# Graph attention: the weighting of four of a chunk's thirteen pairs of tiles moves to the scalar engine

### What does this kernel compute?

```python
xl = (x @ W_lin.T).reshape(N, H, C)
ef = (edge_attr @ W_edge.T).reshape(-1, H, C)
x_j, x_i = xl[src], xl[dst]
alpha = (x_i * att_src).sum(-1) + (x_j * att_dst).sum(-1) + (ef * att_edge).sum(-1)
alpha = leaky_relu(alpha, 0.2)
e = exp(alpha - segment_max(alpha, dst)[dst])
denom = segment_sum(e, dst)
msg = x_j * (e / (denom[dst] + 1e-16))[..., None]
out = segment_sum(msg, dst).reshape(N, H * C) + bias + x
return elu(layernorm(out) * ln_gamma + ln_beta)
```

### What does the change do?

Pairs 4, 6, 8 and 10 of each chunk are weighted by the scalar engine: for each of the two tiles and each of the four heads one copy of 128x32, scaled by a column of `e_two`. The vector engine still builds the one-hots of these pairs. A semaphore `s_xa` counts these pairs; GpSimd waits for it beside `s_xw` ahead of each part, and TensorE waits for it (and for the one-hots) ahead of these pairs. The scalar engine's loop is turned so that it weighs chunk i and prepares the exponentials of chunk i + 1 in one pass.

```diff
+BY_SCALAR = (4, 6, 8, 10)
+BY_VECTOR = tuple(p for p in range(PAIRS) if p not in BY_SCALAR)
...
                 for part in RELEASE:
-                    pool.wait_ge(s_xw, PAIRS * i + part[1] // 2)
+                    pairs = part[1] // 2
+                    pool.wait_ge(s_xw, len(BY_VECTOR) * i + sum(p < pairs for p in BY_VECTOR))
+                    pool.wait_ge(s_xa, len(BY_SCALAR) * i + sum(p < pairs for p in BY_SCALAR))
                     pool.sem_inc(s_held, 1)
...
+            def weigh(i, s, j, p):
+
+                act.wait_ge(s_exp, i + 1)
+                act.wait_ge(s_xg[s], 16 * K * (j + 1))
+                act.wait_ge(main.mm, mm(1) + K * i + 2 * p + 2)
+                for k in (2 * p, 2 * p + 1):
+                    for h in range(H):
+                        c = slice(h * C, (h + 1) * C)
+                        last = act.activation(xw3[:, k, c], xg3[s][:, k, c], ACT.Copy, scale=e_two[:, s, h * K + k:h * K + k + 1])
+                last.then_inc(s_xa, 1)
+
+            def weights(n, s, j, more=True, weighing=None):
+
+                if weighing is not None:
+                    for p in BY_SCALAR[:2]:
+                        weigh(*weighing, p)
+                act.activation(brk2[:, :, :, 1:K + 1], lfb[:, :, bass.ds(n * K, K)].unsqueeze(2).broadcast_to([1, 2, H, K]),
                                ACT.Copy).then_inc(s_d0, 1)
                 if more:
                     act.wait_ge(s_xg[s], 16 * K * (j + 1))
-                    next_indices(i + 2, s)
-                    copy_targets(i + 2)
-                act.wait_ge(s_dif, 2 * i + 2)
-                act.wait_ge(main.mm, mm(1) + K * i)
+                    next_indices(n + 2, s)
+                for q in range(2):
+                    if more:
+                        copy_targets(n + 2, q)
+                    if weighing is not None:
+                        weigh(*weighing, BY_SCALAR[2 + q])
+                act.wait_ge(s_dif, 2 * n + 2)
+                act.wait_ge(main.mm, mm(1) + K * n)
                 act.activation(e_two[:, s, :], dif, ACT.Exp).then_inc(s_exp, 1)
...
+            weights(0, 0, 0)
             with act.Fori(0, IT // 2 - 1) as j:
                 for s in range(2):
-                    weights(2 * j + s, s, j)
...
+                    weights(2 * j + s + 1, 1 - s, j + s, weighing=(2 * j + s, s, j))
...
                     if k > 0:
                         onehot(i, k)
+                if p in BY_SCALAR:
+                    return
                 two = slice(2 * p, 2 * p + 2)
...
                     if k % 2 == 0:
-                        pe.wait_ge(s_xw, K + PAIRS * i + k // 2 + 1)
+                        p = k // 2
+                        if p in BY_SCALAR:
+                            pe.wait_ge(main.oh, mm(1) + K * i + k + 2)
+                            pe.wait_ge(s_xa, len(BY_SCALAR) * (i + 2) + BY_SCALAR.index(p) + 1)
+                        else:
+                            pe.wait_ge(s_xw, len(BY_VECTOR) * (i + 2) + BY_VECTOR.index(p) + 1)
```

More of the change, by code:

```diff
@@ L308, in build @@
         s_xw = sem("rows_weighted")
+        s_xa = sem("rows_weighted_by_act")
         s_tp = sem("block_turned")
@@ L699, in _ @@
             sdst3_rows = sdst3[:, :, :, :].rearrange("p b n h -> p (b n h)")
[L701 to L711, removed]
@@ L713, in weights, with copy_targets @@
-            def weights(i, s, j, more=True):
-                act.activation(brk2[:, :, :, 1:K + 1], lfb[:, :, bass.ds(i * K, K)].unsqueeze(2).broadcast_to([1, 2, H, K]),
+            def copy_targets(t, q):
+                blocks = nc.values_load_multi_w_load_instructions(
+                    b0_row[0:1, bass.ds(t, 1), 0, q * HK:(q + 1) * HK].rearrange("p o k -> p (o k)"),
+                    engines=(mybir.EngineType.Activation,), min_val=0, max_val=NB - 2,
+                    skip_runtime_bounds_check_because="blocks are below NB - 1")[1]
+                act.wait_ge(s_qmm, 2 * t + q + 1)
+                for x, b in enumerate(blocks):
+                    last = act.activation(picked[:, q * HK + x, :], sdst3_rows[:, bass.ds(b * (3 * H), 6 * H)], ACT.Copy)
+                last.then_inc(s_tg, 1)
@@ L726, in _ @@
             act.wait_ge(ready["score_tables"], 1)
+            weights(0, 0, 0)
             with act.Fori(0, IT // 2 - 1) as j:
                 for s in range(2):
-                    weights(2 * j + s, s, j)
-            weights(IT - 3, 0, IT // 2 - 1)
-            weights(IT - 2, 1, IT // 2 - 1, more=False)
-            weights(IT - 1, 0, IT // 2, more=False)
+                    weights(2 * j + s + 1, 1 - s, j + s, weighing=(2 * j + s, s, j))
+            weights(IT - 2, 1, IT // 2 - 1, more=False, weighing=(IT - 3, 0, IT // 2 - 1))
+            weights(IT - 1, 0, IT // 2, more=False, weighing=(IT - 2, 1, IT // 2 - 1))
+            for p in BY_SCALAR:
+                weigh(IT - 1, 0, IT // 2, p)
             std("c4", "ln4")
@@ L792, in _ @@
             dve.sem_inc(s_eau, 2)
-            dve.sem_inc(s_xw, K)
+            dve.sem_inc(s_xw, 2 * len(BY_VECTOR))
+            dve.sem_inc(s_xa, 2 * len(BY_SCALAR))
             for n in range(3):
```

### What does the profiler show before the change?

One profiled execution on the slowest core, in us unless ns is written; L12 is line 12 of the kernel. 1 busy time (PEld: TensorE's weight loads), 2 busy tenths in 40 slices (PEclk: granted clock), 3 DMA queues, 4 the chain that ended last, 5 costly groups with the idle time before them and its releaser, 6 DMA issues.

```text
span 3116.7 us, 50171 instructions
## 1 busy us (share of the span) xinstructions
PE 2156.7 (69%) x13338; PEld 1827.3 (59%) x13339; DVE 1636.8 (53%) x4074; ACT 533.3 (17%) x1534; POOL 1639.0 (53%) x1623
## 2 busy tenths in 40 slices
PE   1888869686766666676666653577777777767773
PEld 1333339486455665665655552577767777767773
DVE  7888662634553434334343344555555555555556
ACT  3666643322200000000000001111111111111101
POOL 0000000000277777777777763777777777777750
PEclk7888879888866666666666765555555555555555
DMA  3000000000722222222222213222222222322210
GB/s 57 0 0 0 0 1 0 1 0 4 208 60 58 60 58 58 61 58 61 58 58 61 58 43 92 72 71 70 82 72 70 70 70 71 83 71 71 60 39 21
DMA packets 184999, 164.07 MB, mean 53 GB/s; under 512 B 136910, under 2 KB 151099, under 8 KB 184955
## 3 DMA queue, kind: packets, MB, share of 16 engines
q0 software_dynamic: 51584, 107.40, 14.6%
q1 hardware_dynamic: 133371, 56.12, 7.2%
HBM read 146.00 MB, written 17.41 MB: 52 GB/s over the span
## 4 chain that ended last, share of the span: by engine, by line
POOL 37%; PE 20%; issue 17%; DVE 9%; PEld 7%; DMA 4%; ACT 2%; ACTq 1%; DVEq 1%; SPq 0%; POOLq 0%; PEldq 0%
POOL arena L553 21%; POOL arena L571 16%; PE ps L1510 7%; PEld ps L1451 7%; PE ps L1607 6%; DMA arena<-tab,idx_two 3%; DVE arena L748 2%; PE ps L1608 2%; PE ps L1488 1%; ACT arena L639 1%; PE ps L1407 1%; DVE arena L1142 1%; ACTq L633 1%; DVE arena L1233 1%; DVE st L777 1%
## 5 line engine op out<-in xcount | busy, mean ns | idle before, releaser
L553 POOL DMA_INDIRECT arena<-tab,idx_two x806 | 774.9, 961 | 1076.2 <-issue 1070.7
L571 POOL DMA_INDIRECT arena<-tab,idx_two x806 | 862.4, 1070 | 302.2 <-issue 294.3
L1407 PE MATMUL ps<-arena 128*128 128x128 f32 x3224 | 679.9, 384 | 347.0 <-DMA arena<-tab,idx_two 240.8
L1407 PEld LDWEIGHTS ps<-arena 128*128 128x128 f32 x3224 | 600.4, 282 | 426.7 <-issue 426.7
L1607 PE MATMUL ps<-arena 128*128 128x128 f32 x1660 | 640.0, 490 | 95.0 <-DVE ps L1252 47.7
L893 DVE TENSOR_SCALAR arena<-wide,rel 128x256 f32<-128x256 f32 x806 | 251.6, 386 | 558.9 <-PE ps L1407 558.7
L1607 PEld LDWEIGHTS ps<-arena 128*128 128x128 f32 x1660 | 445.9, 329 | 111.1 <-issue 108.6
L1608 PEld LDWEIGHTS ps<-arena 128*128 128x128 f32 x1660 | 453.9, 333 | 0.0
L1608 PE MATMUL ps<-arena 128*128 128x4 f32 x1660 | 355.1, 284 | 0.0
L1510 PE MATMUL ps<-arena 128*128 128x350 bf16 x806 | 266.1, 480 | 68.3 <-ACT arena L639 42.6
L1142 DVE TENSOR_SCALAR arena<-wide,rel 128x256 f32<-128x256 f32 x806 | 254.8, 353 | 2.8
(11 more groups left out here) (225 smaller groups left out, 1856.6 us busy)
## 6 DMA issues: line engine op xcount, KB each, us to landing
arena<-tab,idx_two POOLq DMA_INDIRECT x1612, 2.5
arena<-dst_lo_row SPq DMA_DIRECT2D x31, 832.0 KB
tab<-arena SPq DMA_DIRECT2D x26, 512.0 KB, 2.6
arena<-in_edge_attr_dram SPq DMA_DIRECT2D x30, 208.0 KB, 3.8
tab<-arena SPq DMA_DIRECT2D x1, 1716.0 KB, 10.7
arena<-in_dst_dram SPq DMA_DIRECT2D x4, 338.0 KB
out_dram<-X SPq DMA_DIRECT2D x1, 896.0 KB
out_dram<-X SPq DMA_DIRECT2D x1, 640.0 KB
```

Of the source, the lines that this page charges most:

```text
L553: pool.indirect_dma_start(out=xg[:, k, :], out_offset=None, in_=tab2, in_offset=bass.IndirectOffsetOnAxis(ap=idx_two[:, s, k:k + 1], axis= ...
L571: pool.indirect_dma_start(out=xg3[s][:, k, :], out_offset=None, in_=tab3, in_offset=bass.IndirectOffsetOnAxis(ap=idx_two[:, s, k:k + 1], a ...
L1407: return pe.matmul(acc[:, bass.ds(b * P + w * P, P)], one, xg[:, k, :], start=False, stop=False, skip_group_check=True)
```

### How long did it take before?

| | us |
|---|---|
| median of 3 runs | 3121.07 (3117.03 to 3124.63) |
| the profiled execution, its time | 3118.49 |
| its span in the profile | 3116.7 |
| TensorE matmul busy | 2156.7 (69%) |
| vector engine busy | 1636.8 (53%) |
| GpSimd busy | 1639.0 (53%) |
| scalar engine busy | 533.3 (17%) |

### What did the forecast say?

GpSimd's gathers were taken to bound attention. Of their excess of about 102 us, 4/13 is 31 us, lowered to 23 us for changed phases, giving likeliest 3098 us, range 3060 to 3132.

### What happened to the run time?

The edit saved 0.69% of the run time.

The changed kernel takes 3097.90 us (median of 4 runs, 3096.63 to 3099.86), the kernel before 3119.05 us beside it: a ratio of 0.9931, 95% interval 0.9914 to 0.9948. That is 21 us faster, and 3098 had been forecast.

A forecast was written before the change was run, and what follows sets the result against it.

The forecast's parts named there:

- GpSimd's gathers set the pace: Attention stage: 771 gathers busy 826.8 us plus 235.0 us idle before them make up all of the 1,060 us looked at.
- next to no gather waits for the weightings: Attention stage: of 235.0 us idle before the gathers, 227.0 us is issue and only 7.9 us the vector engine's weighting.
- time can only come out of the gathers' own length: Attention stage: the next gather waits for no other engine; 52 us of weightings leaving the vector engine are off the path.
- the scalar engine's part and GpSimd's added wait stay off the path: Attention, per chunk: copies of about 4 us fit a period near 36 us; GpSimd's wait hides behind the gather in flight.
- about 102 us of the gathers' time is disturbance by the vector engine: Attention stage: 771 gathers at 1.072 us against 0.94 undisturbed, an excess of about 102 us, put to pairs ending in a weighting.
- 4/13 of it, 31 us, belongs to the four pairs: Attention gathers: moving 4 of 13 weightings per chunk removes 4/13 of the gathers' excess, 31 us.
- deals the phases anew: Attention, vector engine: its shift of 0.4 us per removed weighting changes which pairs collide with gathers.
- a little has to be taken off for it: Attention gathers: because collisions depend on phase, the expected gain was taken as 23 us instead of 31 us.
- The way to the slower side: Attention: two more of nine remaining pairs fall under a gather, half a microsecond each, 31 us, giving 3152 us; slower 0.17.

### Why the prediction came out right, and where it was wrong

The main cause: the time came out of GpSimd's gathers, not because four weightings less disturb them, but because the vector engine's later instructions moved earlier against them. Attention runs at the pace of its 806 gathers (26 to a chunk, whose thirteen pairs are numbered 0 to 12), each 0.94 us when left alone; in the kernel before they were held for 103.1 us in all, in the changed one for 80.1 us, and the first-to-last stretch of gathers fell by the same 23.0 us (1107.7 to 1084.7). With the four weightings left off the vector engine, but a sum of 0.41 us that holds no gather in the place of each, the kernel took 3119.75 us beside 3117.58 for the kernel before: the gain was gone. The place that gained most is pair 9: in 25 chunks of the kernel before, the last scan of the next chunk's maxima started 0.17 to 0.18 us ahead of a gather, which took 1.96 to 1.98 us; in 19 chunks of the changed kernel it started 0.07 to 0.13 us behind, and the gather took 1.18 to 1.24 us.

- That GpSimd's gathers set the pace, that next to no gather waits for the weightings, and that time can only come out of the gathers' own length: right. The gathers' busy time fell by 23.0 us, the idle time before them by 0.2 us (of 302 us), and what follows the last gather went from 98.6 to 99.1 us.
- That the scalar engine's part and GpSimd's added wait stay off the path: right, though mis-sized. A pair was put at about 1 us of copies, by the 121 ns of the smaller copies in place, and took 1.79 us, some 7 us a chunk rather than 4; the scalar engine's busy time rose from 533.3 to 728.3 us, and of GpSimd's idle time in the stage 0.6 us is put to it.
- That about 102 us of the gathers' time is disturbance by the vector engine: right (103.1 us by the trace).
- That 4/13 of it, 31 us, belongs to the four pairs: wrong. This is the step that failed. Put down to the pair behind which each held gather ends, the four had cost 1.5 us; pairs 7, 9 and 12 cost 71.9 us of the 103.1. The disturbance isn't spread, since in every chunk the vector engine's chain of the next chunk's maxima starts from the landing of gathers (all 265.0 us of its first step's wait in the kernel before ended there) and so meets the gathers at nearly the same place.
- That the shift of the remaining work "deals the phases anew", and that a little has to be taken off for it: the mechanism was the right one, but it stood as a correction of the sum where it is nearly all of it. Pair 9 fell from 27.3 to 9.2 us and pair 7 from 21.9 to 14.8, while pair 2 with the target scores rose from 6.2 to 14.8. That the total came out at 21 us, near the 23 that were forecast, is a coincidence of the two. With only pairs 6 and 8 moved the kernel took 3117.60 us (no gain), with only 4 and 10 moved 3107.44 us; an equal cost per weighting would have given about 3107 for both, and the second hits that by other means: its gain came mainly from gathers held by compares, 7.5 us before and 0.3 us with that change.
- The way to the slower side, new collisions of the pairs that stay, put at 31 us: it exists, in a smaller size. In the changed kernel pair 2 with the target scores lost 8.6 us. With a sum ahead of pair 9 in the kernel before, pairs 11 and 12 began to hold one gather together and lost 19.1 us; that kernel was still 10 us faster, at 3107.98 us, because pair 9 gave 27.0.

What holds a gather is told by its end. As a rule a long hold ends 0.82 us after the unbroken run of vector instructions that was under way about 0.12 us after the gather's start (2456.19 against 2455.37, 2414.32 against 2413.50, 2457.88 against 2457.06 us in three kernels). There are exceptions: in the kernel before, 29 gathers, 2.4 us of holds in all, ended as long after a compare although a weighting followed it without a break. A smaller kind, held by a compare near its end, ends about 0.12 us after that compare. The Trainium skill, page "SBUF — State Buffer", section "A bandwidth-pool intuition that's wrong (but worth ruling out)", has a software-issued DMA beside a vector-engine copy blocked until the vector instruction's end plus about 115 ns; the second kind agrees with it (25 gathers of the kernel before ended 0.12 to 0.13 us after a compare), the first ends 0.82 us after. The same page of the Trainium skill, section "Who interferes with whom", has a vector instruction with two inputs in SBUF contend with a GpSimd instruction that reads SBUF, and a `tensor_reduce` never contend on this chip. The trace agrees: weightings with two inputs end the long holds, and no hold ends behind one of the 124 sums that ran in the place of the four weightings. That section of the Trainium skill also infers that a `tensor_tensor` does not stall the issue of such a DMA; here weightings and the multiplications of the next paragraph, both `tensor_tensor`, do, and the measurement decides.

The stage before attention, in the kernel before, shows single kinds of instruction. A multiplication of 128x416 with both inputs in SBUF (L1002) holds a gather by itself:

```profile
982.54 0.57 DVE L1002 TENSOR_TENSOR arena<-arena,U 128x416 f32<-128x416 f32 x1
982.81 1.12 POOL L553 DMA_INDIRECT arena<-tab,idx_two  x1 [0.30 <-issue]
```

All 20 gathers there with such a multiplication still running 0.17 to 0.31 us after their start took 0.98 to 1.12 us and ended 0.81 to 0.83 us after it. The 90 gathers with only a sum (L1005) under way about 0.12 us after their start took no more than 0.95 us, and of 198 with only compares (L893) 193 took no more than 0.96 us.

What stays open: why in attention compares ahead of a weighting hold a gather in some places and let it in at others. A run with only one of these kinds in attention wasn't tried.

### What carries over to other kernels?

Where a queue of GpSimd's gathers sets the pace, count how long each gather is beyond its undisturbed time and find the instruction after whose end it ends; here the cost belonged to a few places of the chunk, and a share by number of instructions said little. If the work beside the gathers is locked to them in every round, a change of its length can move all later collisions, so a result is to be read per place and not as a saving of the work removed. An instruction that holds no gather, set between two that do, can pay although the engine does more: 12 us of sums, one of 394 ns ahead of pair 9 in 30 chunks of the kernel before, took 10 us off the kernel.

### What did the runs show of the hardware?

- A gather left alone took 0.94 us of GpSimd with 0.30 us of issue between two; held, one took 2.67 us, where two compares, a weighting, two compares and a weighting ran beside it without a break (the kernel before with a sum added ahead of pair 9).
- At pair 9 a quarter of a microsecond decided: with the last scan of the next chunk's maxima 0.17 us ahead of the gather, the gather took 1.97 us (kernel before); with it 0.08 us behind, 1.19 us (changed kernel).
- A multiplication with two inputs in SBUF held a gather by itself (20 of 20 that it overlapped by 0.17 to 0.31 us, up to 1.12 us each), while a sum held none of 90.
- Eight scaled copies of 128x32 on the scalar engine took 1.79 us: each is recorded at 306 ns, and they overlap to 0.22 us each in the run. So the 128x256 pair that cost the vector engine 0.42 us cost the scalar engine more than four times as much.
